# A post-norm decoder layer on eight cores: masked Q waited for later, x loaded earlier, ternary weight in pieces, other orders

### Which function is being tuned?

```python
# x (64, 256, 256), ctx (64, 77, 256); 16 heads of 16
q, k, v = split(x @ Wq.T + bq), split(x @ Wk.T + bk), split(x @ Wv.T + bv)
attn = softmax(where(causal, einsum('bhsd,bhtd->bhst', q, k) / sqrt(16), -inf))
y = einsum('bhst,bhtd->bhsd', attn, v).transpose(0, 2, 1, 3).reshape(B, S, E)
x = layernorm(x + y @ Wp.T + bp)
w = softmax(einsum('bqd,bkd->bqk', x, ctx) - 1e9 * above_diagonal)
x = layernorm(x + einsum('bqv,bvd->bqd', w, ctx))
scale = maximum(mean(abs(weight)), 1e-5)
ternary = clip(round(weight / scale), -1, 1)
x = layernorm(x + einsum('bsi,oi->bso', x, ternary * scale))
```

### Which lines change?

- `scores` waits for the masked Q (`qB_ok`) at the third score step of a chunk; before, it waited for it at the first.
- ScalarE copies the first K and Q (`kq`) before it splits the second x; GpSimd makes the first masked Q before it splits the second x. The sync queue loads the second xT right behind the third weight, before the copies of the mask rows.
- `ternary`, one step of VectorE, becomes `tern_scale`, two `tern_sign` and `tern_join`, with row maxima and other steps between them.
- The first `warmA` is now 16 matmuls of 32 rows by 128 columns into `ps_max` and `ps_st`; the others stay one matmul of 512 columns. The lists hold 9 `warmA`, 14 `warmB` and 20 `warmC` where they held 11, 8 and 19.
- The orders of all five lists are new.

```diff
@@ -49,51 +49,50 @@
 
 ORDER = {
     "tensor":
-        "qk warmA*4 s qk s bias_row s abs_sum v s warmA*6 s mT warmA s qk s qk s av warmB s mT warmB*2 s v s av "
-        "warmB s av warmB s mT warmB*2 s qk s qk s av warmB s mT av s v s proj s av s mT s qk s qk s av h1T s "
-        "score mT av s v s av pT s xav s proj mT av s qk s h2T qk s ffn av s mT av h1T s score v s av pT s xav s "
-        "proj mT av s qk s h2T qk s ffn av s mT av h1T s score av s v av s proj s mT av pT s qk s xav qk s av "
...
+        "qk warmA*3 s qk s v abs_sum s bias_row warmA s warmA*3 s warmA mT warmA s qk s qk s av warmB s mT "
+        "warmB*3 s v s av warmB s av warmB s mT warmB*3 s qk s qk s av warmB s mT av warmB s v s proj s av "
+        "warmB*2 s mT av s h1T qk s score qk s pT av s xav mT av s v s av warmB s proj s mT av h2T s qk s h1T qk "
+        "s score ffn s mT pT av s v s xav s proj s mT av*2 s qk s h1T qk s score av s av mT pT h2T s v ffn s xav "
...
     "scalar":
-        "xT_hi w_hi*3 xT_hi kq w_hi kq v_copy xT_hi nmT exp kq exp kq exp*2 nmT exp xT_hi v_copy exp*3 nmT "
-        "ynT_hi exp kq exp kq exp*2 nmT ynT_hi exp xT_hi v_copy exp*3 nmT norm0 exp kq exp ynT_hi kq exp "
...
+        "xT_hi w_hi*3 kq xT_hi w_hi kq xT_hi v_copy nmT exp kq exp kq exp*2 nmT exp xT_hi v_copy exp*2 ynT_hi "
+        "exp nmT exp kq exp kq exp*2 nmT ynT_hi exp xT_hi v_copy exp*3 nmT norm0 ynT_hi exp h1T_copy kq exp "
...
     "vector":
-        "xT_lo w_lo*3 abs_part maxr w_lo maxr bias_copy maxr ternary maxr least maxr*4 least maxr*3 y maxr least "
-        "ynT maxr*4 least y maxr ynT maxr*2 z0 stats0 maxr least aggr0 maxr y maxr ynT maxr*2 least maxr sc y "
...
+        "xT_lo w_lo*3 maxr w_lo abs_part maxr tern_scale tern_sign maxr bias_copy tern_sign maxr least tern_join "
+        "maxr*4 least maxr*3 y maxr least ynT maxr*4 least y maxr ynT maxr*2 z0 stats0 maxr aggr0 least y maxr "
...
     "gpsimd":
-        "xT_lo qB*2 bias*3 xT_lo negmax sel qB sel qB sel negmax sel*2 xT_lo sel div sel negmax sel ynT_lo sel "
-        "qB sel qB sel negmax div sel ynT_lo sel xT_lo sel*2 negmax pow0 bias sel div sel qB sel ynT_lo qB sel "
...
+        "qB xT_lo qB xT_lo bias*2 negmax bias sel qB sel qB sel negmax sel*2 xT_lo sel div sel negmax ynT_lo "
+        "sel*2 qB sel qB sel negmax div sel ynT_lo sel xT_lo sel*2 negmax pow0 div sel bias sel ynT_lo qB sel qB "
...
     "sync":
-        "load_xT load_w load_vecs load_w*2 copy_masks load_xT load_x load_ctx load_w*2 load_bp load_x load_ctx "
-        "load_x load_ctx load_xT*5 load_x load_xT load_ctx load_x store load_ctx load_x store load_x load_ctx "
-        "load_x store load_ctx store load_ctx store*5 ",
+        "load_xT load_w load_vecs load_w*2 load_xT copy_masks load_w*2 load_bp load_x load_ctx load_x load_ctx "
+        "load_x load_ctx load_xT*5 load_x load_ctx load_xT load_x store load_ctx load_x load_ctx load_x store*2 "
+        "load_x load_ctx*2 store*6 ",
 }
 
 
@@ -256,7 +255,7 @@
         w_hi_ok, w_lo_ok, abs_ok, mm_abs, tern_ok, bvbc_ok, mm_bias, bias_ok = (
             sem(n) for n in "w_hi_ok w_lo_ok abs_ok mm_abs tern_ok bvbc_ok mm_bias bias_ok".split())
         cst, vcst, idle_ok = sem("cst"), sem("vcst"), sem("idle_ok")
-        masks_ok = sem("masks_ok")
+        masks_ok, half_ok, sign_ok = sem("masks_ok"), sem("half_ok"), sem("sign_ok")
         MASKS = 1 + 2 * LEVELS
         CONSTANTS = 7 + T
 
@@ -588,13 +587,21 @@
                 last.then_inc(bvbc_ok, 1)
 
 
-            def ternary(n, k):
+            def tern_scale(n, k):
                 dve.wait_ge(mm_abs, 1)
                 step(dve.tensor_scalar(fscale[:, :], ps_tail[0][:, 0:1], 1.0 / (E * E), EPS, ALU.mult, ALU.max))
                 for i, half in enumerate((0.5, -0.5)):
-                    step(dve.tensor_scalar(wf_half[:, i:i + 1], fscale[:, :], half, None, ALU.mult))
-                for i, beyond in enumerate((ALU.is_gt, ALU.is_lt)):
-                    step(dve.tensor_scalar(wf_sign[:, i], w_raw[:, 4], wf_half[:, i:i + 1], None, beyond))
+                    dve.tensor_scalar(wf_half[:, i:i + 1], fscale[:, :], half, None, ALU.mult).then_inc(half_ok, 1)
+
+
+            def tern_sign(i, k):
+                dve.wait_ge(half_ok, 2)
+                dve.tensor_scalar(wf_sign[:, i], w_raw[:, 4], wf_half[:, i:i + 1], None, (ALU.is_gt, ALU.is_lt)[i])\
+                    .then_inc(sign_ok, 1)
+
+
+            def tern_join(n, k):
+                dve.wait_ge(sign_ok, 2)
                 dve.tensor_tensor(out=wfT[:, :, :], in0=wf_sign[:, 0], in1=wf_sign[:, 1], op=ALU.subtract)\
                     .then_inc(tern_ok, 1)
 
@@ -723,7 +730,8 @@
                                   in1=flat4(h2T_hi[:, n % NB, span(n, k)]).bitcast(F32),
                                   op=ALU.subtract).then_inc(h2T_lo_ok, len(halves(n, k)))
 
-            run("vector", dict(w_lo=w_low, xT_lo=lambda n, k: split_x(dve, n), abs_part=abs_part, ternary=ternary,
+            run("vector", dict(w_lo=w_low, xT_lo=lambda n, k: split_x(dve, n), abs_part=abs_part, tern_scale=tern_scale,
+                               tern_sign=tern_sign, tern_join=tern_join,
                                bias_copy=bias_copy, maxr=max_read, least=least, y=y_read, ynT=ynT_of, z0=z0, z1=z1, z2=z2,
                                stats0=stats(0), stats1=stats(1), stats2=stats(2), aggr0=aggregate(0), aggr1=aggregate(1),
                                aggr2=aggregate(2), sc=score_max, rsum=row_sum, h2T_lo=h2T_low, norm2=normalize_output))
@@ -753,7 +761,14 @@
 
 
             def warm_early(n, k):
-                stay_warm(ps_av)
+                if n == 0:
+                    both = wqk_hi[0][:, :, :, :].rearrange("p i c o -> p (i c o)")
+                    banks = [b[:, at:at + P] for b in (ps_max, ps_st) for at in (0, 512)]
+                    for i in range(16):
+                        at = slice(HW * (i % 4), HW * (i % 4) + HW)
+                        pe.matmul(banks[i % 4], both[at, 0:P], both[at, P:2 * P], start=True, stop=True)
+                else:
+                    stay_warm(ps_av)
 
 
             def warm_mid(n, k):
@@ -846,6 +861,7 @@
                         pe.wait_ge(mask_in[2], D)
                     if m % 4 == 0:
                         pe.wait_ge(kq_ok, m // 4 + 1)
+                    if m % 4 == 2:
                         pe.wait_ge(qB_ok, m // 4 + 1)
                     if m > 0:
                         pe.wait_ge(max_ok, m)
```

More of the change, by code:

```diff
@@ L51 @@
     "tensor":
[6 rows of a table removed]
-        "warmC*2 score warmC*3 proj h2T pT proj xav ffn h1T warmC score warmC h1T warmC pT score xav warmC h2T "
-        "pT warmC*2 xav ffn h2T warmC*3 ffn h2T warmC*3 ffn ",
-    "scalar":
-        "xT_hi w_hi*3 xT_hi kq w_hi kq v_copy xT_hi nmT exp kq exp kq exp*2 nmT exp xT_hi v_copy exp*3 nmT "
-        "ynT_hi exp kq exp kq exp*2 nmT ynT_hi exp xT_hi v_copy exp*3 nmT norm0 exp kq exp ynT_hi kq exp "
[L63 to L70, removed]
@@ L71 @@
-    "vector":
-        "xT_lo w_lo*3 abs_part maxr w_lo maxr bias_copy maxr ternary maxr least maxr*4 least maxr*3 y maxr least "
-        "ynT maxr*4 least y maxr ynT maxr*2 z0 stats0 maxr least aggr0 maxr y maxr ynT maxr*2 least maxr sc y "
-        "rsum maxr ynT maxr*2 z1 least maxr stats1 z0 aggr1 stats0 maxr aggr0 y maxr h2T_lo maxr ynT least z2 "
-        "maxr y stats2 maxr sc ynT aggr2 rsum maxr norm2 maxr least z1 stats1 maxr z0 aggr1 stats0 maxr aggr0 y "
-        "maxr h2T_lo maxr least z2 ynT maxr y stats2 maxr aggr2 sc ynT norm2 rsum maxr y maxr least z0 ynT maxr "
[7 rows of a table removed]
@@ L84 @@
-    "gpsimd":
-        "xT_lo qB*2 bias*3 xT_lo negmax sel qB sel qB sel negmax sel*2 xT_lo sel div sel negmax sel ynT_lo sel "
-        "qB sel qB sel negmax div sel ynT_lo sel xT_lo sel*2 negmax pow0 bias sel div sel qB sel ynT_lo qB sel "
[L87 to L92, removed]
[8 rows of a table added]
@@ new lines @@
+    "scalar":
+        "xT_hi w_hi*3 kq xT_hi w_hi kq xT_hi v_copy nmT exp kq exp kq exp*2 nmT exp xT_hi v_copy exp*2 ynT_hi "
+        "exp nmT exp kq exp kq exp*2 nmT ynT_hi exp xT_hi v_copy exp*3 nmT norm0 ynT_hi exp h1T_copy kq exp "
+        "softmax kq exp p2T exp nmT exp xT_hi ynT_hi exp norm1 v_copy exp ynT_hi exp nmT h2T_hi exp norm0 kq exp "
+        "h1T_copy kq exp softmax exp nmT p2T exp xT_hi ynT_hi exp v_copy exp*2 nmT exp norm0 kq exp h1T_copy "
+        "ynT_hi kq exp norm1 softmax exp nmT p2T h2T_hi exp xT_hi ynT_hi v_copy exp*3 nmT exp kq exp norm1 kq "
+        "exp ynT_hi h2T_hi exp nmT norm0 exp v_copy ynT_hi h1T_copy exp softmax exp p2T exp nmT norm0 exp kq "
+        "ynT_hi exp h1T_copy kq exp norm1 softmax exp nmT p2T h2T_hi exp ynT_hi v_copy exp*3 nmT exp norm0 exp "
+        "ynT_hi h1T_copy exp norm1 exp nmT h2T_hi softmax exp ynT_hi exp*2 ynT_hi p2T exp norm0 h1T_copy ynT_hi "
+        "norm1 softmax p2T h2T_hi norm0*2 h1T_copy*2 softmax*2 p2T*2 norm1 h2T_hi norm1 h2T_hi norm1 h2T_hi ",
@@ new lines @@
+    "vector":
```

(12 more changed lines are left out.)

### What did one profiled run look like?

How to read it: one execution, slowest core, us unless ns; L and a number is a source line. 1 busy time by engine, 2 the same in 40 slices (tenths; PEclk the granted TensorE clock), 3 DMA queues, 4 the chain that set the end, 5 groups by cost and what they waited for, 6 DMA issues and landing times.

```text
span 238.8 us, 6704 instructions; the slowest of 8 cores (232.6 to 238.8 us)
## 1 busy us (share of the span) xinstructions
PE 217.3 (91%) x2635; PEld 165.7 (69%) x2635; DVE 162.8 (68%) x387; ACT 121.8 (51%) x240; POOL 128.4 (54%) x226
## 2 busy tenths in 40 slices
PE   7589599899997999999999999999999999998770
PEld 2377287658676877787788787888778777766440
DVE  5247612473756155978897876857997996876995
ACT  4421023355544356395638466673665567546640
POOL 7317313365647346486649575752775456543431
PEclk9979756999997589999999999999999999999996
DMA  6980100010021000210030011100120020010012
GB/s 140 213 261 5 44 0 3 1 48 0 3 57 35 3 0 9 73 37 3 3 115 4 5 47 44 29 3 0 47 72 3 3 73 1 3 45 4 0 44 88
DMA packets 8417, 9.35 MB, mean 39 GB/s; under 512 B 889, under 2 KB 6722, under 8 KB 8386
## 3 DMA queue, kind: packets, MB, share of 16 engines
q1 hardware_dynamic: 8386, 8.92, 13.3%
HBM read 6.77 MB, written 2.10 MB: 37 GB/s over the span
## 4 chain that ended last, share of the span: by engine, by line
PE 72%; DVE 15%; issue 4%; POOL 3%; ACT 2%; DMA 2%; SPq 1%; POOLq 0%; DVEq 0%; ACTq 0%
PE ps_max L866 22%; PE ps_head L737 16%; PE ps_av L926 8%; PE ps_tail L737 5%; DVE rowmax L612 4%; PE ps_st L877 3%; PE ps_tail L745 3%; PE ps_max L872 3%; PE ps_tail L965 3%; PE ps_tail L998 2%; DVE bnst L676 2%; PE ps_st L883 2%; PE ps_tail L982 2%; DMA xT_raw<-in_xT 2%; DVE o_sb L701 1%
## 5 line engine op out<-in xcount | busy, mean ns | idle before, releaser
L612 DVE TENSOR_REDUCE rowmax<-ps_max 128x6 f32<-128x768 f32 x64 | 60.9, 951 | 46.7 <-PE ps_max L872 46.1
L498 ACT ACTIVATE probs<-ps_st 128x768 f32<-128x768 f32 x64 | 51.9, 810 | 48.3 <-PE ps_st L883 47.9
L378 POOL TENSOR_SCALAR_AFFINE_SELECT probs<-probs 128x512 f32<-128x512 f32 x64 | 40.7, 636 | 45.3 <-ACT probs L498 45.2
L866 PE MATMUL ps_max<-k_all,q_all 16*128 16x256 f32 (+1 forms) x256 | 31.6, 365 | 10.9 <-DVE rowmax L612 4.4
L866 PEld LDWEIGHTS ps_max<-k_all,q_all 16*128 16x128 f32 x256 | 24.5, 195 | 19.6 <-issue 13.9
L866 PE MATMUL ps_max<-k_all,q_odd 32*128 32x256 f32 (+1 forms) x256 | 32.5, 371 | 0.0
L877 PE MATMUL ps_st<-q_all,k_all 16*128 16x256 f32 (+1 forms) x256 | 32.1, 372 | 0.0
L436 POOL TENSOR_TENSOR rstd<-vareps,neg_half 128x2 f32<-128x2 f32 (+1 forms) x27 | 18.3, 678 | 23.8 <-DVE negmean L691 17.1
L877 PE MATMUL ps_st<-q_odd,k_all 32*128 32x256 f32 (+1 forms) x256 | 30.6, 358 | 0.0
L866 PEld LDWEIGHTS ps_max<-k_all,q_odd 32*128 32x128 f32 x256 | 24.1, 200 | 6.2 <-issue 1.5
L926 PE MATMUL ps_av<-probs,v_ext 128*32 128x128 f32 (+1 forms) x512 | 27.2, 332 | 0.1
(11 more groups left out here) (142 smaller groups left out, 491.7 us busy)
## 6 DMA issues: line engine op xcount, KB each, us to landing
xT_raw<-in_xT SPq DMA_DIRECT2D x8, 256.0 KB, 3.6
xt<-in_x SPq DMA_DIRECT2D x8, 256.0 KB, 3.0
out<-o_sb SPq DMA_DIRECT2D x7, 256.0 KB, 2.2
w_raw<-in_weights SPq DMA_DIRECT2D x5, 256.0 KB, 4.7
ctx_sb<-in_ctx SPq DMA_DIRECT2D x8, 77.0 KB
ctxT<-in_ctxT SPq DMA_DIRECT2D x8, 77.0 KB
out<-o_sb SPq DMA_DIRECT2D x2, 128.0 KB, 1.7
mask_rows<-mask_rows SPq DMA_DIRECT2D x3, 16.0 KB, 3.2
```

The source lines that it names most:

```text
L378: pool.affine_select(out=part, in_=part, compare_op=ALU.is_ge, fill=0.0, base=0, pattern=[[0, 4], [1, P]], channel_multiplier=-1).then_inc ...
L498: act.activation(probs[:, g % 2, r].rearrange("p b h q -> p h b q"), ps_st[:, :].rearrange("p (h b q) -> p h b q", h=2, b=4)[:, :, 0:3], A ...
L612: dve.tensor_reduce(rowmax[:, g % 2, r // 2, 2 * (r % 2):2 * (r % 2) + 2, :], ps_max[:, :].rearrange("p (h w) -> p h w", h=2)[:, :, 0:3 * ...
L866: return pe.matmul(ps_max[:, 512 * h + at:512 * h + at + keys.stop - keys.start], q[:, queries], key[:, keys], start=start, stop=False, sk ...
```

### What were the times without the change?

| | before |
|---|---|
| time, median of 3 runs (lowest to highest) | 242.04 us (240.5 to 243.15) |
| profiled execution: its own time | 240.54 us |
| profiled execution: span of the slowest core (of all cores) | 238.8 us (232.6 to 238.8) |
| TensorE busy | 217.3 us, 91% of the span |
| VectorE, GpSimd, ScalarE busy | 162.8, 128.4, 121.8 us |
| chain of waits: TensorE, VectorE, "issue" | 72%, 15%, 4% |
| mean granted TensorE clock of the cores | 0.929 to 0.956 of full speed |

### What was expected?

The prediction took TensorE to bound most of the span, so head savings pass through to the end. It summed 3 + 2.5 + 3 + 1 - 2.5 = 7 us of gain, giving 235 us, range 230 to 241.5.

### Faster or slower?

Change in run time: -4.7%.

The kernel after the change takes 229.02 us (median of 4 runs, 228.9 to 229.49) beside 241.27 us for the kernel before (4 runs, 240.26 to 243.15). The ratio is 0.9531, with a 95% interval of 0.9506 to 0.9556. The medians differ by 12.2 us; by the ratio it is 11.3 us less.

The account below looks back on a forecast made before the run.

Parts of the forecast that it names:

- TensorE is the limit, and time saved at the head passes through to the end: Whole span: TensorE busy 91% and 72% of the chain of waits, so head time lost is not won back later.
- First step earlier by 3 us: Head: keys copied first, masked Q awaited two steps later; first score step near 9.5 us instead of 12.68, 3 us.
- 2.5 us for the ternary weight in pieces: Head, from 21.74 us: row maxima between the pieces on VectorE remove TensorE's 2.53 us wait, 2.5 us gained.
- 3 us for a shorter first half-clock stretch: 30 to 40 us, clock 0.50: earlier waits gone and unread matmuls filling others shorten it, 3 us gained.
- 1 us for the second half-clock stretch: 76 to 84 us: earlier waits gone and unread matmuls filling others shorten this stretch too, 1 us gained.
- The new orders behind it: Behind the head: no gain of their own counted beyond the second stretch, only new waits within the 2.5 us deduction.
- 2.5 us to be paid for unread matmuls and new waits: Deduction: some five more unread matmuls, about 0.25 us each, partly on needed time, plus waits from new orders; 2.5 us.
- The way to the other side: Both half-clock stretches stay, a third of 10 us costs 5 us, waits cancel head gains: 247 us; slower had chance 0.09.

### Why was the prediction wrong?

The forecast was 235 us with a range of 230 to 241.5 us, a gain of 7 us; the kernel takes 229.02 us, 12.2 us less than before by the medians. The direction and the main cause were right. The main cause is the head, the first 44 us, where TensorE no longer stands as long and no longer works as long at half clock (1.2 GHz) afterwards: the changed head alone, on the old orders behind it, took 232.05 us beside 241.52 us, 9.5 of the 12.2 us. What failed lies behind the head: of the new orders the sum held 1 us of gain and otherwise only a cost, and they brought several microseconds.

- *TensorE is the limit, and time saved at the head passes through to the end.* Right. On the slowest cores the first row maximum came 4.4 us earlier, the ninth 6.1 us, and the last 12.6 us, of which only 1 us was lost again behind it.
- *First step earlier by 3 us; 2.5 us for the ternary weight in pieces; 3 us for a shorter first half-clock stretch.* Together 8.5 us. The first score step did start 3.0 us earlier (9.67 against 12.68 us). The changed head alone gave 9.5 us, but this is not all the head's own: as means of the eight cores the 20th row maximum came 7.2 us earlier, and 1.5 us more came up to the 24th, because the second half-clock stretch shrank as well. So the three terms were rather too high than too low. They are not separate terms, either. With the start of the score steps put back alone (second x and last weights loaded later, second x split ahead of the first keys, masked Q waited for at the first step) the kernel took 235.5 us (the middle of its three shorter runs), 6.5 us more; with the ternary weight in one stretch alone, 232.59 us, 3.6 us more. In both, most of the growth of the mean span of the eight cores was lost clock, the length of the head times what the granted clock lacks to 1.00: 3.5 of 5.5 us and 2.7 of 3.4 us. A hole of TensorE in the head was paid once as a wait and once more at half clock.
- *1 us for the second half-clock stretch (76 to 84 us before), with unread matmuls to fill holes.* This is the first failed term. Over all cores the stretch before had cost 3.6 us of lost clock on average, and after the change none: the granted clock stays at 1.00 from 44 to 100 us on all eight cores. Altering the order of three engines around the 20th step alone saved 2.5 us (239.04 against 241.52 us) and removed the stretch on every core. The mechanism was off as well: without the four unread matmuls behind the 16th step the kernel took 228.63 us and kept its clock, and adding them to the old order gave 241.79 us with the stretch still there on six of eight cores. In the run that removed the stretch, useful work went into the hole, an attention product between the transpose of the maxima and the step that waits for it, and TensorE's wait there fell from 1.0 to 0.2 us. The unread matmuls did not stand in that hole; whether one there would have held the clock too was not tried.
- *The new orders behind it, put at nothing but new waits.* This is the second failed term, left out without a reason. Between the 24th and the last row maximum the kernel after is 3.0 us shorter (109.3 against 112.4 us as means of the eight cores), at a granted clock of 1.00 in both and with TensorE idle for 1.1 us in both on the slowest cores. It has 28 matmuls fewer there and 26 more between the 20th and the 24th: useful work was moved forward, to where TensorE had stood or worked at half clock. With the changed head on the old orders the same way took 111.8 us, so the orders carry 2.5 of the 3.0 us. Behind the last row maximum 1.2 us were lost again.
- *2.5 us to be paid for unread matmuls and new waits.* A deduction that no row carried, and the runs show parts of it: four unread matmuls less saved 0.4 us, the time behind the last row maximum is longer by 1.2 us, and in the head TensorE has a new wait of up to 1.8 us, next to where its wait of 2.53 us stood before. What all of it cost together, no run shows.
- *The way to the other side, small unread matmuls that do not hold the clock and a third stretch in the middle, at 247 us.* It did not come. That the small matmuls do not keep the clock over a long hole was seen, with the old start: after a wait of 4.65 us the clock was 0.50 from 14 to 24 us with them in place. After the change there is no such hole.

By the row maxima of the slowest cores the 11.6 us between the two spans are 6.0 us up to the 20th, 3.5 us up to the 24th, 3.1 us up to the last, and 1.0 us lost behind it. Not settled is how the 6.5 us of the start divide between the load order, the earlier copy of the keys and the later wait for the masked Q: these were undone together. Nor is it settled which of the three engines' orders around the 20th step matters most.

### What carries over to other kernels?

Where the granted clock falls after a wait, price the wait twice: once as standing time, once as the stretch at 1.2 GHz behind it, which here was the larger part (3.5 of 5.5 us, 2.7 of 3.4 us). Read every half-clock stretch over all cores before pricing it, and ask for each which wait comes ahead of it and whether the change removes that wait; removing one such wait brought 2.5 us where the stretch had lost 3.6 us of clock, and the forecast had 1 us for it. Fill such a hole with work that is waiting anyway, as the attention product here, and count what the work moved forward saves later; a deduction for "new waits" should rest on a row, or be small.

### What did the runs show of the hardware?

Three of VectorE's instructions took two to six times as long beside GpSimd's operations on whole tiles. The comparison of 128x512 values took 0.48 and 0.49 us alone and 1.16 and 1.37 us beside `xt<-xt,bias_bc`; the subtraction of two tiles 0.69 us alone, 1.81 us beside the same and 1.63 us beside the split of x; the 16-element `negmax` 0.18 us alone and 1.01 us. The row maxima, which read PSUM, took 0.94 to 0.96 us in all these rows. So moving the first comparison ahead of the bias additions by itself makes it 0.7 us shorter (1.16 against 0.49 us).

The Trainium skill, page "SBUF — State Buffer", section "Who interferes with whom", says that VectorE and GpSimd share a pair of ports, that a VectorE instruction with two inputs in SBUF contends with GpSimd's reads, and that the reduction does not contend. This trace agrees: `negmax`, which takes both inputs from `rowmax` and needs 0.18 us alone, ends at 20.08 + 1.01 = 21.09 us, and half of GpSimd's 2.49 us for two additions from 19.79 us is over at 21.04 us.

The clock fell without a wait longer than 1.0 us. In the kernel before, on core 0, the longest waits of TensorE from 64 to 80 us were 1.0 and 0.9 us, and it was busy 4.99 of the 6 us from 70 to 76 us, yet the granted clock was 0.72 in these 6 us and 0.57 from 76 to 84 us.
